# Two stacked ShuffleNet-style convolution units: x's transposes run in two row tiles of the PE array

## The chip, the cores and the metric

The kernel is one program on one core of a Trainium2 chip. The metric is the device time of one execution in microseconds (us), the median of several executions. A core has five engines that run their own instruction streams and meet at semaphores: TensorE (PE; its weight loads are shown as PEld), VectorE (DVE), ScalarE (ACT), GpSimd (POOL) and SyncE (SP), which here issues every DMA. TensorE reads SBUF and writes PSUM, which has eight banks of 512 float32 values in each of 128 partitions.

## The reference

The input x is (32, 56, 56, 512) in float32. Two identical layers follow one another, each with its own weights:

```python
h = group_conv1x1(x, w1, b1)          # 8 groups, 512 -> 128 channels
h = relu(bn(h, bn1)); h = channel_shuffle(h, 8)
h = bn(depthwise3x3(h, dw_w, dw_b), bn2); h = bn(h, bn3)
h = bn(group_conv1x1(h, w2, b2), bn4) # 8 groups, 128 -> 512 channels
x = relu(x + h)
```

All batch norms have fixed statistics, so they fold into scales and shifts.

## The kernel before

**Tiling.** An image is cut into four units of 14 rows (784 pixels); 128 units in all. In x's layout a tile has 112 pixels (two image rows) on the partitions and 512 channels behind each; a unit has seven such tiles. The unit is worked in two parts, of four tiles (448 pixels) and of three (336 pixels): `PARTS`. The 512 channels are four chunks of 128 (`CHUNKS`).

**The work of one unit.** x arrives with pixels on partitions, but the first convolution needs channels there. So `transposes` turns x on TensorE: the x tile (112 pixels by 128 channels) is the stationary operand, the identity matrix the moving one, and the result lands in PSUM banks 4 to 7, one per chunk. ScalarE copies it to `xt_sb` in pairs of banks (`x_pair`). `conv1` multiplies by w1 and lands in banks 4 and 5 for the first layer and 6 and 7 for the second; ScalarE applies relu into `h_sb` (`h_part`) and makes the first of nine depthwise taps (`tap0`); VectorE does the other eight (`tap`, one instruction each over 784 pixels). SP moves the sum to `q_sb` in another partition order (`move`, four DMAs). Then `mid_part` closes the first layer in banks 0 to 3: w2 times q, plus a bias, plus x itself, which is transposed a second time and accumulated there. ScalarE applies relu into `mid_sb` (`mid_pair`). The second layer runs in the same way from `mid_sb`, and `out_part` closes it, again in banks 0 to 3, with pixels on the partitions. Its transposes of `mid_sb` already go in two row tiles: channels 0-63 and 64-127 of a chunk are transposed by two matmuls at the same time in the two halves of the array's rows. Two row tiles that run together write to different banks, which is what the table `CROSSED = ((0, 1), (2, 3), (1, 0), (3, 2))` arranges: in each of four groups the lower half works on the first chunk of the pair and the upper half on the second; groups 2 and 3 return to the banks of groups 0 and 1, and so wait for those groups on the semaphore `o_half`. `o_filled` is raised after groups 2 and 3, when the banks of a pair are complete.

**The order.** One step handles six units at different stages at once. In step s TensorE does, in this order: `mid_part` part 0 of unit s-3; `conv1` of layer 1 for unit s-4; `out_part` part 0 of unit s-6; `transposes` part 0 of unit s; `mid_part` part 1; `transposes` part 1; `out_part` part 1; `conv1` of layer 0 for unit s. Between two of these blocks that use banks 0 to 3, ScalarE has to empty those banks: `mid_part` waits for `o_ready`, `out_part` for `mid_ready`. ScalarE follows the same order, two evacuations per block, one as soon as the first pair of banks is filled and one for the second. TensorE's stream is written out for all steps; ScalarE, VectorE and SP loop over images with four steps in the body. VectorE does 16 taps per step, in the order of `TAP_ORDER`: eight of unit s-2 or s-1 in layer 0, eight of unit s-5 or s-4 in layer 1. The first of them, (0, 6, 0), needs `h_ready[0]` of the next unit in the image, which ScalarE makes at the end of the step before. On SP a step is: load x part 0 (after `mid_filled`), move of layer 0, store part 0, load x part 1, move of layer 1, store part 1.

## Time and profile before

| quantity | value |
|---|---|
| median of 3 runs | 2095.66 us (2093.3 to 2097.47) |
| the profiled execution: its time, its span | 2091.27 us, 2089.5 us |
| PE busy | 1983.5 us, 95% |
| DVE busy | 1974.8 us, 95% |
| ACT busy | 1704.2 us, 82% |
| granted TensorE clock, mean | 0.986 |

Busy time is the time in which at least one instruction of the engine was under way. Matmuls overlap one another in the pipeline, so a busy PE says little about how much faster a block of them could be; the starts of one block and the next tell more. ACT and DVE instructions also overlap by some 0.1 us at their ends.

### The profile page before, as it was taken

The page shows a single profiled execution, that of the slowest core. Times are in us where ns is not written, and L with a number is a line of the kernel's source. Part 1 is how long each engine was busy: PE and PEld are TensorE (multiplying, and loading weights), DVE is VectorE, ACT ScalarE, POOL GpSimd, SP SyncE. Part 2 cuts the span into 40 slices and gives each one's busy share as a digit, 9 for nine tenths or more (in the row PEclk, how much of TensorE's full clock was granted, in tenths as well). Part 3 has the DMA queues.
Part 4 walks back from the last instruction along what each step waited for, and adds up shares of the span by engine and source line. Part 5 has one row for each costly group of instructions (what it writes and reads, how often), then busy time and mean ns, then how long its engine had stood idle before and what let it go on. Part 6 is the DMA issues. An engine that isn't in the chain of part 4 may idle for free.

```text
span 2089.5 us, 73809 instructions
## 1 busy us (share of the span) xinstructions
PE 1983.5 (95%) x29730; PEld 1445.6 (69%) x29730; DVE 1974.8 (95%) x2135; ACT 1704.2 (82%) x2307; POOL 6.9 (0%) x9
## 2 busy tenths in 40 slices
PE   3899999999999999999999999999999999999985
PEld 2567777777777777777777777767777767777764
DVE  4999999999999999999999999999999999999983
ACT  1788888888888888888888888888888888888863
POOL 1000000000000000000000000000000000000000
PEclk7999999999999999999999999999999999999997
DMA  5689999999999999999999999999999999999954
GB/s 116 158 246 261 257 262 262 261 256 260 263 260 260 259 259 261 259 261 257 261 263 259 257 261 259 262 256 259 261 262 256 260 260 258 262 259 260 259 161 147
DMA packets 259954, 518.12 MB, mean 248 GB/s; under 512 B 25984, under 2 KB 26240, under 8 KB 259712
## 3 DMA queue, kind: packets, MB, share of 16 engines
q1 hardware_dynamic: 259712, 514.22, 88.5%
q8 instruction: 234, 3.83, 0.8%
q14 instruction: 8, 0.07, 0.0%
HBM read 205.84 MB, written 205.52 MB: 197 GB/s over the span
## 4 chain that ended last, share of the span: by engine, by line
PE 70%; issue 9%; ACT 7%; DVE 5%; DMA 5%; SPq 2%; ACTq 0%; DVEq 0%
PE ps L319 15%; PE ps L297 14%; PE ps L351 10%; PE ps L311 9%; PE ps L341 9%; ACT out_sb L449 7%; PE ps L287 6%; DMA q_sb<-acc_sb 5%; PE ps L334 4%; DVE acc_sb L611 4%; PE ps L315 2%; SPq L217 2%; ACT h_sb L418 0%; DMA x_sb<-x 0%; ACT mid_sb L438 0%
## 5 line engine op out<-in xcount | busy, mean ns | idle before, releaser
L611 DVE SCALAR_TENSOR_TENSOR acc_sb<-h_sb,taps_sb,acc_sb 128x784 f32<-128x784 f32 x2048 | 1949.9, 1028 | 66.8 <-ACT h_sb L418 59.8
L449 ACT ACTIVATE out_sb<-ps 112x1024 f32<-112x1024 f32 (+1 forms) x512 | 441.9, 915 | 219.7 <-PE ps L351 219.7
L438 ACT ACTIVATE mid_sb<-ps 128x896 f32<-128x896 f32 (+1 forms) x512 | 394.8, 822 | 91.8 <-PE ps L319 91.8
L319 PEld LDWEIGHTS ps<-ident_sb,x_sb 112*128 112x128 f32 x3584 | 347.8, 142 | 103.8 <-issue 103.8
L287 PE MATMUL ps<-ident_sb,x_sb 112*128 112x112 f32 x3584 | 395.5, 262 | 11.2 <-DMA x_sb<-x 9.0
L319 PE MATMUL ps<-ident_sb,x_sb 112*128 112x112 f32 x3584 | 401.8, 264 | 0.0
L408 ACT COPY xt_sb<-ps 128x896 f32<-128x896 f32 (+1 forms) x512 | 392.8, 828 | 10.8 <-PE ps L287 10.5
L287 PEld LDWEIGHTS ps<-ident_sb,x_sb 112*128 112x128 f32 x3584 | 353.2, 142 | 23.5 <-issue 13.4
L418 ACT ACTIVATE h_sb<-ps,shift_c 128x448 f32<-128x448 f32 (+1 forms) x512 | 274.8, 593 | 35.2 <-PE ps L297 34.2
L311 PE MATMUL ps<-q_sb,w_sb 32*128 32x448 f32 (+1 forms) x2048 | 240.9, 538 | 42.6 <-ACT out_sb L449 21.0
L351 PE MATMUL ps<-ident_sb,mid_sb 64*112 64x64 f32 x7168 | 278.3, 225 | 0.0
L351 PEld LDWEIGHTS ps<-ident_sb,mid_sb 64*112 64x112 f32 x7168 | 238.5, 131 | 38.5 <-issue 1.2
L428 ACT ACTIVATE acc_sb<-h_sb,taps_sb 128x784 f32<-128x784 f32 x256 | 243.7, 952 | 22.6 <-DMA q_sb<-acc_sb 4.2
L341 PE MATMUL ps<-w_sb,q_sb 32*112 32x128 f32 x7168 | 242.3, 270 | 0.0
L341 PEld LDWEIGHTS ps<-w_sb,q_sb 32*112 32x112 f32 x7168 | 235.5, 174 | 6.7
L297 PE MATMUL ps<-xt_sb,w_sb 128*32 128x448 f32 (+1 forms) x2048 | 196.4, 501 | 9.4 <-DVE out_sb L598 8.3
L297 PE MATMUL ps<-mid_sb,w_sb 128*32 128x448 f32 (+1 forms) x2048 | 195.1, 499 | 0.0
L311 PEld LDWEIGHTS ps<-q_sb,w_sb 32*128 32x128 f32 x2048 | 83.6, 183 | 143.0 <-issue 85.2
L315 PE MATMUL ps<-ones_rows,bias_rows 32*128 32x448 f32 (+1 forms) x1024 | 171.3, 637 | 0.0
L334 PE MATMUL ps<-bias_wide,ones_rows 32*112 32x512 f32 (+1 forms) x1024 | 120.1, 457 | 23.2 <-DMA q_sb<-acc_sb 15.2
L334 PEld LDWEIGHTS ps<-bias_wide,ones_rows 32*112 32x112 f32 x1024 | 45.9, 169 | 111.8 <-issue 49.1
L297 PEld LDWEIGHTS ps<-xt_sb,w_sb 128*32 128x32 f32 x2048 | 53.4, 109 | 84.2 <-issue 61.1
(61 smaller groups left out, 166.3 us busy)
## 6 DMA issues: line engine op xcount, KB each, us to landing
x_sb<-x SPq DMA_DIRECT2D x128, 896.0 KB, 6.5
out<-out_sb SPq DMA_DIRECT2D x128, 896.0 KB, 4.9
q_sb<-acc_sb SPq DMA_DIRECT2D x1024, 98.0 KB, 4.5
x_sb<-x SPq DMA_DIRECT2D x128, 672.0 KB, 6.8
out<-out_sb SPq DMA_DIRECT2D x128, 672.0 KB, 5.0
out_sb<-w SPq DMA_DIRECT2D x1, 128.0 KB, 5.8
ident_sb<-ident SPq DMA_DIRECT2D x1, 64.0 KB, 1.9
out_sb<-w SPq DMA_DIRECT2D x4, 16.0 KB, 4.5
```

What stands on the lines that cost most here:

```text
L287: tr = pe.transpose(ps[:, bank + k, TILE * t:TILE * (t + 1)], x_sb[:, uv, first + t, P * c:P * (c + 1)], ident_sb[0:TILE, 0:TILE])
L297: mm = pe.matmul(ps[QUAD * c:QUAD * (c + 1), C1_BANK[n] + part, 0:b - a], w1_sb[:, n, c, :], src[:, c, a:b], start=True, stop=True)
L311: pe.matmul(ps[:, r, 0:b - a], w2_sb[rows, 0, :], q_sb[0][rows, slot, a:b], start=True, stop=False, skip_group_check=True)
L319: tr = pe.matmul(ps[:, c, TILE * t:TILE * (t + 1)], x_sb[:, uw, first + t, P * c:P * (c + 1)], ident_sb[0:TILE, 0:TILE], start=False, stop ...
L334: pe.matmul(ps[0:TILE, r, 0:P * n], ones_rows[rows, 0:TILE], bias_wide[rows, 0:n, :].rearrange("p t c -> p (t c)"), start=True, stop=False ...
L341: pe.matmul(ps[0:TILE, r, P * t:P * (t + 1)], q_sb[1][rows, slot, cut], w2_sb[rows, 1, :], start=False, stop=False, skip_group_check=True)
L351: tr = pe.matmul(ps[0:TILE, c, P * t + HALF * h:P * t + HALF * (h + 1)], mid_sb[rows, uz, c, cut], ident_sb[rows, rows], start=False, stop ...
L408: nc.scalar.copy(xt_sb[:, 2 * pair:2 * pair + 2, a:b], ps[:, bank:bank + 2, 0:b - a])\
L418: nc.scalar.activation(h_sb[n][:, r0:r0 + (b - a) // W, 1:1 + W], ps[:, C1_BANK[n] + part, 0:b - a].rearrange("p (r w) -> p r w", w=W), AC ...
L438: nc.scalar.activation(mid_sb[:, uw, 2 * pair:2 * pair + 2, a:b], ps[:, 2 * pair:2 * pair + 2, 0:b - a], ACT.Relu).then_inc(mid_ready, 1)
L449: nc.scalar.activation(dst.rearrange("p t (r c) -> p r t c", c=P), src, ACT.Relu).then_inc(o_ready, 1)
L611: nc.vector.scalar_tensor_tensor(out=total, in0=window, scalar=taps_sb[:, n, k:k + 1], in1=total, op0=ALU.mult, op1=ALU.add).then_inc(taps ...
```

## The change

Both transposes of x, in `transposes` and in `mid_part`, are done in two row tiles. Pixels 0 to 63 of a tile (`SHARES[0]`) go through the lower half of the array's rows and pixels 64 to 111 (`SHARES[1]`) through the upper half. Where one matmul had a stationary operand of 112 x 128 and a moving one of 112 x 112, there are now two, with 64 x 128 and 64 x 64, and with 48 x 128 and 48 x 48. They go through the chunks by `CROSSED`, like `out_part`, with two new semaphores, `t_half` and `mid_half`. A part of `transposes` was two calls, one per pair of banks, each with its own wait; now it is one call with four groups, and all its waits stand at its start. x's layout in SBUF, the DMAs, ScalarE's and VectorE's instructions stay.

```diff
--- before.py
+++ after.py
@@ -56,6 +56,8 @@
 
 CROSSED = ((0, 1), (2, 3), (1, 0), (3, 2))
 HALF = P // 2
+
+SHARES = (slice(0, HALF), slice(HALF, TILE))
 
 
 
@@ -140,6 +142,7 @@
 
 
         x_loaded = [[sem(f"x_loaded_{u}_{part}") for part in range(2)] for u in range(UNITS)]
+        t_half = sem("t_half")
         t_filled = sem("t_filled")
         xt_ready = sem("xt_ready")
         c1_filled = [sem(f"c1_{n}_filled") for n in range(LAYERS)]
@@ -147,6 +150,7 @@
         tap0_done = [sem(f"tap0_{n}_done") for n in range(LAYERS)]
         taps_done = [sem(f"taps{n}_done") for n in range(LAYERS)]
         q_moved = [[sem(f"q{n}_moved_{slot}") for slot in range(2)] for n in range(LAYERS)]
+        mid_half = sem("mid_half")
         mid_filled = sem("mid_filled")
         mid_ready = sem("mid_ready")
         o_half = sem("o_half")
@@ -274,19 +278,21 @@
                     mm = pe.matmul(ps[:, l, :], ones_sb, diag_4[:, C * l:C * (l + 1)], start=True, stop=True)
                 mm.then_inc(bias_spread, 1)
 
-            def transposes(v, uv, img, part, pair, bank, free):
-
-                if pair == 0:
-                    pe.wait_ge(x_loaded[uv][part], 16 * (img + 1))
-                if free is not None:
-                    pe.wait_ge(*free)
+            def transposes(v, uv, img, part, *free):
+
+                pe.wait_ge(x_loaded[uv][part], 16 * (img + 1))
+                for f in free:
+                    pe.wait_ge(*f)
                 first, n = PARTS[part]
-                for k in range(2):
-                    c = 2 * pair + k
+                for k, cs in enumerate(CROSSED):
+                    if k >= 2:
+
+                        pe.wait_ge(t_half, 4 * v + 2 * part + k - 1)
                     for t in range(n):
-                        tr = pe.transpose(ps[:, bank + k, TILE * t:TILE * (t + 1)],
-                                          x_sb[:, uv, first + t, P * c:P * (c + 1)], ident_sb[0:TILE, 0:TILE])
-                tr.then_inc(t_filled, 1)
+                        for rows, c in zip(SHARES, cs):
+                            tr = pe.transpose(ps[:, 4 + c, TILE * t + rows.start:TILE * t + rows.stop],
+                                              x_sb[rows, uv, first + t, P * c:P * (c + 1)], ident_sb[rows, rows])
+                    tr.then_inc(t_half if k < 2 else t_filled, 1)
 
             def conv1(n, part, src, ready, free):
                 pe.wait_ge(*ready)
@@ -314,13 +320,15 @@
                     rows = slice(QUAD * r, QUAD * (r + 1))
                     pe.matmul(ps[:, r, 0:b - a], bias_rows[rows, 0, P * r:P * (r + 1)], ones_rows[rows, 0:b - a],
                               start=False, stop=False, skip_group_check=True)
-                for c in range(CHUNKS):
+                for k, cs in enumerate(CROSSED):
+                    if k >= 2:
+                        pe.wait_ge(mid_half, 4 * w + 2 * part + k - 1)
                     for t in range(n):
-                        tr = pe.matmul(ps[:, c, TILE * t:TILE * (t + 1)],
-                                       x_sb[:, uw, first + t, P * c:P * (c + 1)], ident_sb[0:TILE, 0:TILE],
-                                       start=False, stop=True, is_transpose=True, skip_group_check=True)
-                    if c % 2 == 1:
-                        tr.then_inc(mid_filled, 1)
+                        for rows, c in zip(SHARES, cs):
+                            tr = pe.matmul(ps[:, c, TILE * t + rows.start:TILE * t + rows.stop],
+                                           x_sb[rows, uw, first + t, P * c:P * (c + 1)], ident_sb[rows, rows],
+                                           start=False, stop=True, is_transpose=True, skip_group_check=True)
+                    tr.then_inc(mid_half if k < 2 else mid_filled, 1)
 
             def out_part(s, u, i, part, free):
                 z, uz, slot = s - LAG_OUT, (u - LAG_OUT) % UNITS, (u - LAG_OUT) % 2
@@ -372,17 +380,18 @@
                 if late:
                     out_part(s, u, i, 0, (mid_ready, 4 * w + 2) if mid else (o_ready, 4 * z))
                 if here:
-                    transposes(s, u, i, 0, 0, 4, (h_ready[0], 2 * s) if active(s, 1) else None)
+                    free = []
+                    if active(s, 1):
+                        free.append((h_ready[0], 2 * s))
                     if back:
-                        free = (h_ready[1], 2 * v + 2)
-                    else:
-                        free = (xt_ready, 4 * s) if active(s, 1) else None
-                    transposes(s, u, i, 0, 1, 6, free)
+                        free.append((h_ready[1], 2 * v + 2))
+                    elif active(s, 1):
+                        free.append((xt_ready, 4 * s))
+                    transposes(s, u, i, 0, *free)
                 if mid:
                     mid_part(s, u, i, 1, (o_ready, 4 * z + 2) if late else (mid_ready, 4 * w + 2))
                 if here:
-                    transposes(s, u, i, 1, 0, 4, (xt_ready, 4 * s + 1))
-                    transposes(s, u, i, 1, 1, 6, (xt_ready, 4 * s + 2))
+                    transposes(s, u, i, 1, (xt_ready, 4 * s + 2))
                 if late:
                     out_part(s, u, i, 1, (mid_ready, 4 * w + 4) if mid else (o_ready, 4 * z + 2))
                 if here:
```

The stream of TensorE in `mid_part` part 0 of a step in the middle of the program, up to the first `conv1` behind it. `ps` is the PSUM tensor, the shape that of the result. Before:

```order
L315 MATMUL ps<-ones_rows,bias_rows 128x448 x4
L319 MATMUL ps<-ident_sb,x_sb 128x112 x16
L297 MATMUL ps<-mid_sb,w1_sb 32x448 [waits xt_ready,mid_ready]
L297 MATMUL ps<-mid_sb,w1_sb 32x448 x3
L297 MATMUL ps<-mid_sb,w1_sb 32x336 [waits mid_ready]
```

And now the start of the block, up to the first wait on the new semaphore (L321 and L328 are the lines L315 and L319 of before):

```order
L321 MATMUL ps<-ones_rows,bias_rows 128x448 x4
L328 MATMUL ps<-ident_sb,x_sb 128x64
L328 MATMUL ps<-ident_sb,x_sb 128x48
...
L328 MATMUL ps<-ident_sb,x_sb 128x64 [waits mid_half]
L328 MATMUL ps<-ident_sb,x_sb 128x48
```

Sixteen matmuls became 32, in 16 pairs, and the ninth pair and the thirteenth wait for the group two before. The same place in `transposes` part 0, behind `out_part` part 0. Before, a wait per pair of banks:

```order
L287 MATMUL ps<-ident_sb,x_sb 128x112 [waits h0_ready,x_loaded_2_0]
L287 MATMUL ps<-ident_sb,x_sb 128x112 x7
L287 MATMUL ps<-ident_sb,x_sb 128x112 [waits h1_ready]
L287 MATMUL ps<-ident_sb,x_sb 128x112 x7
L311 MATMUL ps<-q0_sb,w2_sb 128x336 [waits o_ready]
```

Now (L293 is L287 of before, L317 is L311):

```order
L293 MATMUL ps<-ident_sb,x_sb 128x64 [waits h1_ready,h0_ready,x_loaded_3_0]
L293 MATMUL ps<-ident_sb,x_sb 128x48
...
L293 MATMUL ps<-ident_sb,x_sb 128x64 [waits t_half]
L293 MATMUL ps<-ident_sb,x_sb 128x48
...
L317 MATMUL ps<-q0_sb,w2_sb 128x336 [waits o_ready]
```

The wait for `h1_ready`, which stood in the middle of the block, stands at its head, and the block has two waits on `t_half` inside.

## Rows read from the trace of the kernel before

**Rows 1.** The page: the span.
```profile
span 2089.5 us, 73809 instructions
```

**Rows 2.** Windows, 100 to 2000 us: busy us of an engine, (x instructions), granted clock.
```profile
100.00:2000.00 1900.00, 1863.24 (x28277) 1361.20 (x28279) 1855.35 (x1953) 1616.69 (x2192) 0.00 (x0) 1.00 0.93 259
```

**Rows 3.** Page, costliest groups: count, busy us, mean ns, idle before and releaser.
```profile
L611 DVE SCALAR_TENSOR_TENSOR acc_sb<-h_sb,taps_sb,acc_sb 128x784 f32<-128x784 f32 x2048 | 1949.9, 1028 | 66.8 <-ACT h_sb L418 59.8
L319 PEld LDWEIGHTS ps<-ident_sb,x_sb 112*128 112x128 f32 x3584 | 347.8, 142 | 103.8 <-issue 103.8
L351 PEld LDWEIGHTS ps<-ident_sb,mid_sb 64*112 64x112 f32 x7168 | 238.5, 131 | 38.5 <-issue 1.2
```

**Rows 4.** Timeline, DVE: start us, length us, engine, line, count, [idle before].
```profile
1003.49 30.37 DVE L611 SCALAR_TENSOR_TENSOR acc_sb<-h_sb,taps_sb,acc_sb 128x784 f32<-128x784 f32 x32 [0.28 <-ACT h_sb L418]
```

**Rows 5.** Timeline, PE matmuls, one step of the steady state.
```profile
1003.08 0.98 PE L311 MATMUL ps<-q_sb,w_sb 32*128 32x448 f32 x5
...
1004.24 1.75 PE L319 MATMUL ps<-ident_sb,x_sb 112*128 112x112 f32 x16
1005.92 1.52 PE L297 MATMUL ps<-mid_sb,w_sb 128*32 128x448 f32 x16
1007.38 0.49 PE L334 MATMUL ps<-bias_wide,ones_rows 32*112 32x512 f32 x4
...
1008.67 1.16 PE L351 MATMUL ps<-ident_sb,mid_sb 64*112 64x64 f32 x32
1009.76 1.75 PE L287 MATMUL ps<-ident_sb,x_sb 112*128 112x112 f32 x16
1011.74 0.85 PE L311 MATMUL ps<-q_sb,w_sb 32*128 32x336 f32 x8 [0.22 <-ACT out_sb L449]
...
1012.67 1.37 PE L319 MATMUL ps<-ident_sb,x_sb 112*128 112x112 f32 x12
1013.88 1.31 PE L287 MATMUL ps<-ident_sb,x_sb 112*128 112x112 f32 x12
1015.12 0.43 PE L334 MATMUL ps<-bias_wide,ones_rows 32*112 32x384 f32 x4
...
1016.14 0.99 PE L351 MATMUL ps<-ident_sb,mid_sb 64*112 64x64 f32 x24
1017.06 1.52 PE L297 MATMUL ps<-xt_sb,w_sb 128*32 128x448 f32 x16
1018.66 0.66 PE L311 MATMUL ps<-q_sb,w_sb 32*128 32x448 f32 x4
```

**Rows 6.** Timeline, ACT evacuations of the same step, in pairs.
```profile
1005.35 1.73 ACT L438 ACTIVATE mid_sb<-ps 128x896 f32<-128x896 f32 x2 [0.47 <-PE ps L319]
...
1009.74 1.94 ACT L449 ACTIVATE out_sb<-ps 112x1024 f32<-112x1024 f32 x2 [0.56 <-PE ps L351]
1011.57 1.72 ACT L408 COPY xt_sb<-ps 128x896 f32<-128x896 f32 x2
1013.50 1.35 ACT L438 ACTIVATE mid_sb<-ps 128x672 f32<-128x672 f32 x2 [0.22 <-PE ps L319]
...
1017.00 1.51 ACT L449 ACTIVATE out_sb<-ps 112x768 f32<-112x768 f32 x2 [0.91 <-PE ps L351]
```

**Rows 7.** Timeline, weight loads at the head of block L319.
```profile
1004.24 0.20 PEld L319 LDWEIGHTS ps<-ident_sb,x_sb 112*128 112x128 f32 x2 [0.47 <-issue]
```

**Rows 8.** Timeline, weight loads at the head of block L351.
```profile
1008.67 0.18 PEld L351 LDWEIGHTS ps<-ident_sb,mid_sb 64*112 64x112 f32 x4
```

**Rows 9.** Timeline, all engines, 1000 to 1034 us: layer 1's move on SP.
```profile
1014.72 2.48 SPq L217 DMA_DIRECT2D q_sb<-acc_sb  x4
```

**Rows 10.** The page, DMA issues: count, KB each, us from issue to landing.
```profile
q_sb<-acc_sb SPq DMA_DIRECT2D x1024, 98.0 KB, 4.5
```

**Rows 11.** Waits: waiter, releaser, us in total, times, longest us.
```profile
PE ps L334 <- DMA q_sb<-acc_sb: 15.2, 13, 4.5
```

## The prediction, made before the changed kernel ran

> **What bounds the kernel now.** I first read the windows, to know the steady state. From 100 to 2000 us the clock is 1.00 and VectorE does 1953 taps [rows 2]: one tap in 1900 / 1953 = 0.973 us, a step of 16 taps in 15.57 us. Then VectorE by itself: 32 taps with no gap last 30.37 us, and the last of them counts with its whole 1.03 us [rows 3, 4], so a tap follows the one before by (30.37 - 1.03) / 31 = 0.9465 us, and 16 take 15.14 us. VectorE therefore loses only 15.57 - 15.14 = 0.43 us in a step. What it waits for is ScalarE's `h_sb`, 59.8 of its 66.8 us [rows 3], thus the end of TensorE's step. So VectorE is a floor close beneath, and the loop of TensorE and ScalarE is the present limit.
>
> That loop I read from the block starts in one step [rows 5], cut at each first matmul into banks 0 to 3 (3.08 stands for 1003.08):
> - Q1, `mid_part` 0 to `out_part` 0: 3.08 to 7.38, 4.30 us
> - Q2, `out_part` 0 to `mid_part` 1: 7.38 to 11.74, 4.36 us
> - Q3, `mid_part` 1 to `out_part` 1: 11.74 to 15.12, 3.38 us
> - Q4, `out_part` 1 to the next `mid_part` 0: 15.12 to 18.66, 3.54 us
>
> The sum is 15.58 us. Now I ask of each quarter what ends last, TensorE's own stream or ScalarE's evacuation [rows 6]. In Q2 it is ScalarE: its pair of evacuations ends at 9.74 + 1.94 = 11.68, TensorE starts 0.06 us later, and the row itself says that it sat idle for ScalarE. In Q1 ScalarE is done at 5.35 + 1.73 = 7.08, 0.30 before TensorE gets there: TensorE ends it. In Q3 ScalarE is done at 13.50 + 1.35 = 14.85, TensorE at 15.12: TensorE ends it. In Q4 ScalarE is done at 18.51 and would release at 18.57, TensorE starts at 18.66, and no transposes of x lie there.
>
> **The change part by part.** Removed are per step 56 matmuls of 112 columns: blocks of 16 (L319 and L287, 5.92 - 4.24 = 1.68 us for the first) and of 12 (1.21 and 1.24 us) [rows 5]. Added are 56 pairs of 64 and 48 columns in two row tiles. The nearest row is L351, which has the same count of pairs, four groups and the same two inner waits: 16 pairs take 9.76 - 8.67 = 1.09 us and 12 take 17.06 - 16.14 = 0.92 us, up to the next block [rows 5].
>
> One thing differs: L351 loads 112 columns of weights per matmul, the new blocks 128. How long a load holds the array is seen at the head of a block, where nothing hides it. L319's first two loads span 0.20 us and one lasts 0.142 [rows 3, 7], so the second starts 0.06 after the first; in L351 two per row tile span 0.18, one lasts 0.131, so 0.05 [rows 3, 8]. A pair of L351 takes 1.09 / 16 = 0.068 us with all that its block needs at its ends and inner waits, and by the difference of the two block sizes (1.09 - 0.92) / 4 = 0.043 us without it; a load of 0.05 fits beside. With a load of 0.06 the pair may be paced by the load rather than by the 64 columns; I charge 0.003 us more per pair, 0.071. Bounds for a pair, all included: 0.068, if the wider load hides wholly, and 0.105 (1.68 / 16, L319), if the row tiles bring nothing and the two shares stream one behind the other, 112 columns as today.
>
> The Trainium skill, "TensorE: Matmul & The Clock Gate", section LDWEIGHTS, prices a load at its columns over 1.2 GHz, which would be 107 ns for 128 columns whatever the rows. By that, the pair would be paced by its load and the whole change a loss, as in rival 2. The trace disagrees: L319's matmuls follow each other in 0.105 us with restart and drain included, and its second load starts after 0.06.
>
> Block by block the TensorE time falls by 0.59 twice and by 0.29 and 0.32: 1.8 us a step if nothing else counted. But evacuation counts. The crossed groups give the first pair of banks after 12 of 16 pairs, not after half; in L351 ScalarE starts 9.74 - 8.67 = 1.07 us behind the block's start, and 17.00 - 16.14 = 0.86 in the small part. Today behind L319 it starts after 5.35 - 4.24 = 1.11 and 13.50 - 12.67 = 0.83. So ScalarE starts as late as today, and each quarter can shrink only down to ScalarE's chain:
> - Q1: 1.16 (L311 to L319) + 1.07 + 12 x 0.003 + 1.73 + 0.06 = 4.06; TensorE's own 1.16 + 1.14 + 1.46 (`conv1`) = 3.76. New 4.06, gain 0.24.
> - Q2: 4.36, gain 0. The faster `transposes` part 0 only makes TensorE wait longer, 0.22 + 0.54 = about 0.8 us.
> - Q3: 0.93 + 0.86 + 9 x 0.003 + 1.35 + 0.06 = 3.23; TensorE's own 0.93 + 0.96 + 0.96 = 2.85. `transposes` part 1 now waits at its head for both copies of part 0, done at 11.57 + 1.72 = 13.29, that is 1.55 into the quarter, and it starts 1.89 into it: no stall. New 3.23, gain 0.15.
> - Q4: 3.54, gain 0.
>
> The new loop is 15.19 us, 0.39 us shorter. The windows give today's average as 15.57, so the loop would run at 15.18, and VectorE's floor is 15.14. What is late next is both at once. Two lanes that are so near to each other lose a little to each other; I take 15.20, a gain of 0.37 us a step.
>
> The other edits. The wait for `h_ready[1]` moves to the head of `transposes` part 0; ScalarE makes those two evacuations ahead of its pair at 9.74, which itself starts before `transposes` at 9.76 [rows 5, 6]: nothing. The waits on `t_half` and `mid_half` are inside the 1.09 and 0.92 us. Behind such a wait stands all of TensorE's stream, but nobody reads a bank before its fourth group in either case. SP's x loads wait for `mid_filled` and go out up to 0.6 us earlier, and layer 1's move behind them too; it frees nothing that waits today. ScalarE, VectorE and the DMAs have the same instructions. The program has 14336 more TensorE instructions, weight loads included, at the rate that L351 shows now: no cost.
>
> Steps 6 to 127 run all stages: 122 x 0.37 = 45 us. The six steps before and six after have parts of the blocks: 0 to 12 x 0.39 = 5 us, taken as 1. From the profiled execution's 2091.3 us (span 2089.5 [rows 1] and 1.8 around it) I take 46 and get 2045; the median of the runs is 4.4 us above that execution, so the forecast is 2050 us. At the most, VectorE without a wait: 122 x 0.43 = 52, and the 5 of the ends, gives 2039.
>
> **The rivals.**
> 1. *The gain is only partly there (D).* TensorE arrives at `out_part` 0 earlier against layer 1's move. Today the four DMAs are issued from 1014.72 to 1017.20 and land 4.5 us later, 1021.7 [rows 9, 10]; the next `out_part` 0 begins at 7.38 + 15.58 = 1022.96. It has 1.26 us of slack, and the move goes out with TensorE's `mid_part` 1, so it comes earlier together with it; but 13 waits there, 15.2 us in all with the ramps, show that some transfers are late already [rows 11]. If each step lost half of its gain to them, 23 us are left: 2073.
> 2. *The pair is slower than in L351 (B, C).* On the path lie 12 pairs of Q1 and 9 of Q3, so the whole gain of 0.39 us is gone when a pair takes 0.39 / 21 = 0.019 us more than I charge, 0.090 us. That is the point from which it decides; at 0.090 the time is 2096, no change. If the two row tiles do not overlap, a pair takes L319's 0.105, 0.037 above L351's, and the crossed order remains: Q1 becomes 4.02 + 12 x 0.037 = 4.46, Q3 by TensorE's own 0.93 + 2 x (0.92 + 12 x 0.037) = 3.66; with Q2 and Q4 the loop is 16.02, 0.44 longer: 122 x 0.44 = 54, so 2150 us, slower. For it: 48 rows beside 64, and 128 columns of weights in a 64-row tile, occur in no row. Against it: L351 runs its pairs at the same time with a width of 112.
> 3. *The clock.* TensorE will stand idle for up to 0.8 us twice or three times in a step. Its granted clock is 1.00 between 100 and 2000 us [rows 2], the level of 2.4 GHz, with half of a step, 7.8 of 15.58 us, in transposes [rows 5]. Were it to fall to 1.2 GHz for long stretches, the 1.46 us of each `conv1` and the products in front would near double: over 5 us a step, far beyond 2200. The idle pieces are short, so I give it little.
>
> The Trainium skill, same page, section "PE-mode transpose", says that transposes do not count as busy for the clock in the way matmuls do. By that, the shorter transposes change little in what counts, and the idle time replaces transposes, not products; the trace agrees so far, as the clock is full in spite of them.
>
> **How the numbers follow.** Forecast as worked out, 0.68, by itself 2040 to 2062. Partly there (rival 1), 0.10, 2055 to 2085. Pair between 0.075 and 0.090 us, 0.12, 2062 to 2100. Slower, 0.10: rival 2 beyond its point with 0.08, the clock with 0.02. A change under 0.2% (4 us) can't be told from none. Faster by more than that: 0.68 + 0.10 + 0.07 = 0.85; same 0.05; slower 0.10. The range is 2040 to 2090: it leaves out the slower cases, the top of the middle one and the very bottom.
>
> **What the profile after would show.** L328 blocks of 16 pairs should last 1.1 us and of 12 pairs 0.95 to the next block; ScalarE's L438 should start about 1.1 and 0.9 us behind them. TensorE's idle time at `mid_part` 1 should grow from 0.2 to about 0.8 us, with new idle of about 0.3 us ahead of both `out_part`, put down to L438 of before. VectorE's wait for `h_sb` should shrink from 60 us to some 10 to 20, its tap stay at 0.9465. The step should be 15.2 us and the clock 1.00. I am wrong if a block of 16 pairs takes over 1.2 us, if VectorE's taps get longer, or if a wait for `q_sb` shows in most steps.

## The result: slower, 2120.5 us, though the quiet step is as short as forecast

The changed kernel takes 2120.51 us (median of 4, 2115.45 to 2127.81) against 2094.48 for the kernel before in the same comparison; the ratio is 1.0118, with a 95% interval of 1.01 to 1.0135. The forecast was 2050.

The page of its profile (2124.19 us, span 2121.7). The lines are first the span, busy times and the code transfers of section 3, then groups as in [rows 3]: count, busy us, mean ns, idle before and releaser. L620 is VectorE's tap (L611 before), L328 the transposes in `mid_part` (L319), L317 and L342 the first matmuls of `mid_part` and `out_part` (L311, L334).

```profile
span 2121.7 us, 88145 instructions
...
PE 1807.5 (85%) x36898; PEld 1280.3 (60%) x36898; DVE 1974.4 (93%) x2135; ACT 1693.8 (80%) x2307; POOL 6.9 (0%) x9
...
q8 instruction: 290, 4.75, 1.1%
...
L620 DVE SCALAR_TENSOR_TENSOR acc_sb<-h_sb,taps_sb,acc_sb 128x784 f32<-128x784 f32 x2048 | 1949.6, 1030 | 99.1 <-ACT h_sb L427 88.5
...
L317 PE MATMUL ps<-q_sb,w_sb 32*128 32x448 f32 (+1 forms) x2048 | 245.3, 544 | 122.9 <-ACT out_sb L458 108.8
L328 PEld LDWEIGHTS ps<-ident_sb,x_sb 64*128 64x128 f32 (+1 forms) x7168 | 262.0, 140 | 120.9 <-issue 119.2
```

TensorE is busy 176 us less than the 1983.5 of before, so the row tiles do what they say; but VectorE, whose tap lasts as long as ever, waits for `h_sb` 88.5 us instead of 59.8 [rows 3]. TensorE's code now comes in 290 transfers of 16 KB; before there were 234.

The windows between 100 and 2000 us give the step: 1928 taps instead of 1953 [rows 2], so 16 x 1900 / 1928 = 15.77 us. The clock is 0.99, no longer 1.00.

```profile
100.00:2000.00 1900.00, 1665.23 (x34620) 1181.84 (x34620) 1830.71 (x1928) 1586.28 (x2165) 0.00 (x0) 0.99 0.92 256
```

Yet a quiet step is short. This is its timeline, PE and ACT as in [rows 5, 6], and SP's move of layer 1 as in [rows 9].

```profile
1207.37 1.03 PE L317 MATMUL ps<-q_sb,w_sb 32*128 32x448 f32 x8
...
1209.65 1.73 ACT L447 ACTIVATE mid_sb<-ps 128x896 f32<-128x896 f32 x2 [0.60 <-PE ps L328]
...
1211.52 0.49 PE L342 MATMUL ps<-bias_wide,ones_rows 32*112 32x512 f32 x4 [0.29 <-ACT mid_sb L447]
...
1213.88 1.94 ACT L458 ACTIVATE out_sb<-ps 112x1024 f32<-112x1024 f32 x2 [0.47 <-PE ps L359]
...
1215.88 0.85 PE L317 MATMUL ps<-q_sb,w_sb 32*128 32x336 f32 x8 [0.87 <-ACT out_sb L458]
...
1216.81 1.05 PE L328 MATMUL ps<-ident_sb,x_sb 64*128 64x64 f32 x24
1217.69 1.01 PE L293 MATMUL ps<-ident_sb,x_sb 48*128 48x48 f32 x24
1217.71 1.35 ACT L447 ACTIVATE mid_sb<-ps 128x672 f32<-128x672 f32 x2 [0.29 <-PE ps L328]
...
1218.54 2.79 SPq L221 DMA_DIRECT2D q_sb<-acc_sb  x4
...
1219.12 0.44 PE L342 MATMUL ps<-bias_wide,ones_rows 32*112 32x384 f32 x4 [0.42 <-ACT mid_sb L447]
...
1222.66 0.99 PE L317 MATMUL ps<-q_sb,w_sb 32*128 32x448 f32 x5
1223.83 1.24 PE L328 MATMUL ps<-ident_sb,x_sb 64*128 64x64 f32 x32
1224.94 1.73 ACT L447 ACTIVATE mid_sb<-ps 128x896 f32<-128x896 f32 x2 [0.40 <-PE ps L328]
1224.99 1.52 PE L303 MATMUL ps<-mid_sb,w_sb 128*32 128x448 f32 x16
```

The quarters are 4.15, 4.36, 3.24 and 3.54 us, 15.29 in all, against 15.58 before. A block of 16 pairs takes 1224.99 - 1223.83 = 1.16 us. So 15.77 - 15.29, about half a microsecond a step or 60 us in all, is lost in steps that are not quiet; it is rather more, since both steps shown are the longest kind (number 5 has the mean). The waits between 100 and 2000 us (waiter, releaser: us in total, times, longest) name two things:

```profile
PE ps L342 <- DMA q_sb<-acc_sb: 42.4, 52, 2.6
PE ps L328 <- issue: 12.0, 9, 3.2
PE ps L293 <- issue: 2.6, 2, 1.5
PE ps L317 <- issue: 2.5, 2, 1.5
PE ps L321 <- issue: 2.1, 2, 1.7
```

The first is layer 1's `q_sb`, late in 52 steps (6.3 us in 11 steps before, in the same stretch). The others are stalls in which TensorE waited for nothing that the profile shows; before, there was none. The longest of them, in the timeline:

```profile
1541.97 0.34 PE L328 MATMUL ps<-ident_sb,x_sb 64*128 64x64 f32 x3
...
1545.54 1.41 PE L328 MATMUL ps<-ident_sb,x_sb 48*128 48x48 f32 x21 [3.23 <-issue]
...
1548.62 1.49 PE L349 MATMUL ps<-w_sb,q_sb 32*112 32x128 f32 x24
```

TensorE stops after three matmuls of a block, 3.23 us long, and goes on in the middle of it. A code transfer of 16 KB ran from 1542.95 to 1544.02, after 10 us without one, though they come each 7 us in the mean; the one before it had taken 2.8 us instead of the median of 1.25. TensorE went on 1.5 us behind the end of the transfer. And then L349 takes 1.49 us for what otherwise takes 0.82: the windows show the clock. The columns are as in [rows 2].

```profile
1541.90:1545.50 3.60, 0.41 (x7) 0.20 (x3) 3.60 (x5) 0.69 (x1) 0.00 (x0) 0.94 0.83 271
1545.50:1552.00 6.50, 6.46 (x101) 5.68 (x105) 1.70 (x2) 3.33 (x5) 0.00 (x0) 0.51 0.62 154
1552.00:1560.00 8.00, 7.71 (x159) 4.88 (x152) 6.54 (x7) 6.82 (x11) 0.00 (x0) 1.00 0.78 207
```

It stood at full speed, fell to half (0.51, the 1.2 GHz level) in the last 0.4 us of the stall (hence the 0.94), and was back at 2.4 GHz 6.8 us after the fall. The granted clock falls 11 times between 100 and 1950 us, 55 us at half speed in all; before, never. Nine of the falls come within 2.2 us of a stall of this kind, the shortest of 0.38 us, and two at the end of long waits for `q_sb` (2.5 and 1.9 us).

### The profile page after: what moved, and what is told of

The parts are those of the page before. It is cut to its first block, busy times and chain, and to the rows that moved or that the text cites. A ratio compares the mean times of both kernels' runs of the same rounds, so it can differ in the third digit from the quotient of the medians.

```text
span 2121.7 us, 88145 instructions
## 1 busy us (share of the span) xinstructions
PE 1807.5 (85%) x36898; PEld 1280.3 (60%) x36898; DVE 1974.4 (93%) x2135; ACT 1693.8 (80%) x2307; POOL 6.9 (0%) x9
## 4 chain that ended last, share of the span: by engine, by line
PE 35%; issue 22%; DMA 14%; DVE 12%; ACT 11%; SPq 5%; ACTq 1%; DVEq 0%
DMA q_sb<-acc_sb 14%; DVE acc_sb L620 11%; PE ps L359 7%; PE ps L349 6%; PE ps L328 5%; PE ps L317 5%; ACT out_sb L458 5%; ACT mid_sb L447 4%; SPq L221 4%; PE ps L303 4%; PE ps L342 4%; PE ps L293 2%; ACT h_sb L427 1%; PE ps L321 1%; DMA x_sb<-x 0%
## 5 line engine op out<-in xcount | busy, mean ns | idle before, releaser
L620 DVE SCALAR_TENSOR_TENSOR acc_sb<-h_sb,taps_sb,acc_sb 128x784 f32<-128x784 f32 x2048 | 1949.6, 1030 | 99.1 <-ACT h_sb L427 88.5
L317 PE MATMUL ps<-q_sb,w_sb 32*128 32x448 f32 (+1 forms) x2048 | 245.3, 544 | 122.9 <-ACT out_sb L458 108.8
L328 PEld LDWEIGHTS ps<-ident_sb,x_sb 64*128 64x128 f32 (+1 forms) x7168 | 262.0, 140 | 120.9 <-issue 119.2
L328 PE MATMUL ps<-ident_sb,x_sb 48*128 48x48 f32 (+1 forms) x7168 | 299.3, 231 | 12.0 <-issue 12.0
L293 PE MATMUL ps<-ident_sb,x_sb 64*128 64x64 f32 (+1 forms) x7168 | 289.7, 229 | 18.9 <-DMA x_sb<-x 9.4
L359 PE MATMUL ps<-ident_sb,mid_sb 64*112 64x64 f32 x7168 | 284.1, 228 | 0.0
L293 PEld LDWEIGHTS ps<-ident_sb,x_sb 64*128 64x128 f32 (+1 forms) x7168 | 265.7, 142 | 24.6 <-issue 21.4
L359 PEld LDWEIGHTS ps<-ident_sb,mid_sb 64*112 64x112 f32 x7168 | 244.0, 134 | 39.3 <-issue 3.8
L349 PE MATMUL ps<-w_sb,q_sb 32*112 32x128 f32 x7168 | 252.5, 276 | 0.0
L349 PEld LDWEIGHTS ps<-w_sb,q_sb 32*112 32x112 f32 x7168 | 248.5, 179 | 4.8
L342 PE MATMUL ps<-bias_wide,ones_rows 32*112 32x512 f32 (+1 forms) x1024 | 122.7, 467 | 125.8 <-ACT mid_sb L447 69.0
L317 PEld LDWEIGHTS ps<-q_sb,w_sb 32*128 32x128 f32 x2048 | 84.8, 184 | 215.8 <-ACT out_sb L458 122.8
L303 PE MATMUL ps<-xt_sb,w_sb 128*32 128x448 f32 (+1 forms) x2048 | 201.3, 512 | 12.4 <-DVE out_sb L607 8.3
L342 PEld LDWEIGHTS ps<-bias_wide,ones_rows 32*112 32x112 f32 x1024 | 49.1, 173 | 218.3 <-DMA q_sb<-acc_sb 131.8
L321 PE MATMUL ps<-ones_rows,bias_rows 32*128 32x448 f32 (+1 forms) x1024 | 174.5, 642 | 2.1 <-issue 2.1
```

Of the source, the lines that this page charges most:

```text
L293: tr = pe.transpose(ps[:, 4 + c, TILE * t + rows.start:TILE * t + rows.stop], x_sb[rows, uv, first + t, P * c:P * (c + 1)], ident_sb[rows, ...
L303: mm = pe.matmul(ps[QUAD * c:QUAD * (c + 1), C1_BANK[n] + part, 0:b - a], w1_sb[:, n, c, :], src[:, c, a:b], start=True, stop=True)
L317: pe.matmul(ps[:, r, 0:b - a], w2_sb[rows, 0, :], q_sb[0][rows, slot, a:b], start=True, stop=False, skip_group_check=True)
L328: tr = pe.matmul(ps[:, c, TILE * t + rows.start:TILE * t + rows.stop], x_sb[rows, uw, first + t, P * c:P * (c + 1)], ident_sb[rows, rows], ...
L342: pe.matmul(ps[0:TILE, r, 0:P * n], ones_rows[rows, 0:TILE], bias_wide[rows, 0:n, :].rearrange("p t c -> p (t c)"), start=True, stop=False ...
L349: pe.matmul(ps[0:TILE, r, P * t:P * (t + 1)], q_sb[1][rows, slot, cut], w2_sb[rows, 1, :], start=False, stop=False, skip_group_check=True)
```

## The experiments

Theories at the start: F, TensorE's written-out code comes too late; Q, layer 1's moves come too late; C, the shorter transposes leave TensorE too idle for its clock. The table gathers what the runs gave. "Stalls" are TensorE's waits for nothing shown and "late q" its waits for `q_sb`, both between 100 and 2000 us (us, times); "falls" counts falls of the clock between 100 and 1950 us; the step is 16 x 1900 over the taps of the window, which takes in a little of the program's last, incomplete steps. Stalls, late q and falls are of one profiled execution each, the time of a kernel is the median of 4 to 10. m1 stands for the move of layer 1 first.

| kernel | median us | ratio to before, 95% | step us | stalls | late q | falls |
|---|---|---|---|---|---|---|
| before | 2094 to 2098 | 1 | 15.57 | none | 6.3, 11 | 0 |
| changed | 2120.5 | 1.0118 (1.01 to 1.0135) | 15.77 | 20.4, 16 | 42.4, 52 | 11 |
| 1 mid_part alone | 2084.7 | 0.9944 (0.992 to 0.9968) | 15.45 | 3.8, 5 | 40.3, 56 | 2 |
| 2 transposes alone | 2083.2 | 0.9932 (0.9911 to 0.9952) | 15.45 | 1.7, 2 | 12.6, 16 | 0 |
| 3 changed, few stores | 2061.0 | 0.9826 (0.9809 to 0.9842) | 15.29 | 3.8, 7 | 3.5, 4 | 3 |
| 4 changed, m1 | 2087.8 | 0.995 (0.9928 to 0.9973) | 15.47 | 19.9, 26 | none | 11 |
| 5 mid_part alone, m1 | 2055.8 | 0.9812 (0.9789 to 0.9835) | 15.32 | 2.7, 4 | 1.9, 4 | 0 |
| 6 transposes alone, m1 | 2076.3 | 0.9906 (0.9886 to 0.9926) | 15.37 | 3.5, 4 | none | 0 |
| 7 as 4, tiled filler | 2150.3 | 1.0253 (1.0214 to 1.0293) | 15.98 | 57.0, 48 | none | 23 |
| 8 before, m1 | 2088.4 | 0.9965 (0.9955 to 0.9975) | 15.52 | 0.5, 1 | none | 0 |
| 9 as 4, full-array filler | 2100.6 | 1.002 (0.9998 to 1.0043) | 15.59 | 20.8, 27 | none | 7 |
| 10 as 5, tiny matmuls | 2139.7 | 1.021 (1.0189 to 1.0232) | 15.92 | 0.4, 1 | none | 0 |
| 11 as 7, few stores | 2068.9 | 0.9874 (0.9843 to 0.9905) | 15.35 | 11.2, 12 | none | 3 |
| 12 as 4, less code | 2059.2 | 0.9814 (0.9792 to 0.9836) | 15.30 | 8.1, 8 | 1.3, 3 | 3 |

### 1 and 2. Each half of the change alone

The edit of 1 takes `transposes` and its calls back to the kernel before, that of 2 the transposes in `mid_part`.

> The row tiles in mid_part alone; transposes as before. Both theories have the same quiet step: on ScalarE's chain, quarters of 4.06, 4.36, 3.23 and 3.54 us, 15.2 us. Theory F (TensorE's stream is written out, its code comes by DMA, and the changed kernel asks for it faster than it comes while the DMA engines are full): half of the added instructions, so stalls of TensorE with nothing to wait for become rare and the time is 2048 to 2070 us. Theory C (the clock falls because the shorter transposes leave TensorE too idle, 0.9 us ahead of part 1 of mid_part): that idle piece goes back to 0.2 us, the clock stays at 1.00 between 100 and 2000 us. Theory Q (layer 1's moves to q come late because the loop is shorter): the loop is as short as in the changed kernel, so the waits for q_sb stay as long, some 40 us between 100 and 2000, and the time is above 2085.

> The row tiles in transposes alone; mid_part as before. The quiet step has quarters of 4.30, 4.36, 3.17 and 3.54 us, 15.37 us: without stalls 2071 us. Theory F: half of the added instructions, as many as with mid_part alone, few stalls: 2068 to 2080. Theory C: the idle piece ahead of mid_part 1 is as in the changed kernel, so clock drops stay: above 2085. Theory Q: the loop is shortened by half, the waits for q_sb about 20 us, 2075 to 2090.

Either half is faster than before, both together are slower: that alone says that the loss is no property of one tiled block by itself. With `mid_part` alone the stalls all but go, as F has it, and the waits for q stay at 40 us, as Q has it; the time, 2084.7, is Q's (above 2085) within its error and well above F's range. The idle piece has gone and so have most falls (2 of 11 are left; C had none). With the transposes alone, the idle piece is there (TensorE waits 102 us in all for `out_sb`) and the clock never falls: C in its plain form is out. The time, 2083.2, is in Q's range and above F's; the waits for q are 12.6 us, where Q had put 20.

### 3. Fewer stores

Five of the seven tiles of the output are left out:

```diff
-sp.dma_start(out_v[z][:, t:t + n, :], out_sb[0:TILE, slot, t:t + n, :]).then_inc(stored[slot][part], 16)
+sp.dma_start(out_v[z][:, t:t + 1, :], out_sb[0:TILE, slot, t:t + 1, :]).then_inc(stored[slot][part], 16)
```

> The changed kernel, but only the first tile of each part of the output is stored, 2 of 7 tiles, so some 36% of the DMA bytes are gone. Theory F and theory Q both hang on full DMA engines: the stalls and the late q_sb go, TensorE stays at full clock and the time is 2040 to 2050, the 15.2 us step in every step. Theory C (too little work for the clock by itself, with nothing late): TensorE's stream is the same and the idle ahead of mid_part 1 too, so drops stay and the time stays above 2090.

The same TensorE stream with less load on the DMA engines (0.73 busy instead of 0.92; 372 MB instead of 519, so 28% of the bytes are gone and not 36%):

```profile
100.00:2000.00 1900.00, 1691.73 (x35537) 1202.60 (x35532) 1885.87 (x1988) 1627.57 (x2222) 0.00 (x0) 1.00 0.73 188
```

Stalls, late q and falls nearly vanish at once, and the step is 15.29 us. F and Q both hang on busy DMA engines, C by itself is refuted again. The time, 2061, is 11 us above the range given: the 1988 taps make a step of 15.29 us, with 3.8 us of stalls, 3.5 us of late q and three falls still in it.

### 4. The move of layer 1 ahead of the load of x

SP's order in the second half of a step was load, move, store; now it is move, load, store.

```diff
 for part in range(2):
-    fetch(part)           # wait for mid_filled, load x
+    if part == 0: fetch(0)
     ...                   # wait for the taps, move
+    if part == 1: fetch(1)
     ...                   # wait for o_ready, store
```

> The changed kernel, with SP's move of layer 1 issued ahead of the load of part 1 of x instead of behind it, so about 1 us earlier, and ahead of 672 KB in the DMA rings. Theory Q: the waits for q_sb at out_part go (from 42 us between 100 and 2000 to below 10) and with them most of the clock drops: 2045 to 2070. Theory F: the stalls that end 1.2 to 2 us behind a code transfer stay, among them those put down to q_sb, and the time stays within 1% of the changed kernel's, 2100 to 2130.

The waits for q are gone, from 42.4 us to none, and 33 us of the time with them (2120.5 to 2087.8): Q is a cost of its own. But the stalls are as before, and so are the 11 falls; the waits of the window:

```profile
PE ps L334 <- issue: 14.4, 14, 2.5
PE ps L299 <- issue: 4.1, 8, 1.8
```

(L334 and L299 are the tiled transposes here.) All 8 gaps of TensorE over 0.95 us in the steady state end 1.4 to 1.9 us behind the end of a code transfer, which come each 7 us. By chance fewer than one gap in ten would end there. Each of the 11 falls stands within 2.5 us of a stall, the shortest of 0.46 us. Neither theory's range held the whole; both causes are there.

### 5, 6 and 8. The order on SP with each half, and with none

> Row tiles in mid_part alone, and SP's move of layer 1 ahead of the load of part 1. If three things cost the changed kernel its gain, late q (taken away by the order on SP), code that comes late (half of the added instructions here) and a clock that drops after such a stall because TensorE is idle 0.9 us a step ahead of part 1 of mid_part (0.2 us here), all three are gone: a step of 15.28 us nearly throughout, clock at 1.00 from 100 to 2000 us, 2056 to 2068 us. If the order on SP brings nothing here, 2080 to 2088 as with mid_part alone.

> Row tiles in transposes alone, and the move of layer 1 first. The quiet step was 15.39 us with transposes alone; without late q it stays so: 2070 to 2080 us, and at most one or two clock drops, as with transposes alone, though TensorE is idle 0.9 us a step ahead of part 1 of mid_part. If that idle piece alone tipped the clock, there would be ten drops and more and the time would be over 2085.

> The kernel before, with the move of layer 1 first. Its loop has 1.26 us of slack for q, and its waits for q_sb at out_part come to 6.3 us between 100 and 2000 us, the steps with a late q to a few us in all. So 2088 to 2096 us, hardly a gain: if it were much faster, below 2085, the order on SP would be worth something by itself, and not through the change.

Numbers 6 and 8 came as expected, and 5 but for 0.2 us under its range. Number 5 leaves no work out, and at 2055.8 us it beats both kernels (0.981 of the one before). Its window, and the start of `out_part` part 0 in five steps one behind the other:

```profile
100.00:2000.00 1900.00, 1823.63 (x32204) 1306.64 (x32204) 1881.61 (x1984) 1628.53 (x2223) 0.00 (x0) 1.00 0.89 262
...
1003.67 0.49 PE L346 MATMUL ps<-bias_wide,ones_rows 32*112 32x512 f32 x4 [0.29 <-ACT mid_sb L450]
...
1018.88 0.49 PE L346 MATMUL ps<-bias_wide,ones_rows 32*112 32x512 f32 x4 [0.30 <-ACT mid_sb L450]
...
1034.08 0.49 PE L346 MATMUL ps<-bias_wide,ones_rows 32*112 32x512 f32 x4 [0.21 <-ACT mid_sb L450]
...
1049.29 0.49 PE L346 MATMUL ps<-bias_wide,ones_rows 32*112 32x512 f32 x4 [0.29 <-ACT mid_sb L450]
...
1064.58 0.49 PE L346 MATMUL ps<-bias_wide,ones_rows 32*112 32x512 f32 x4 [0.29 <-ACT mid_sb L450]
```

Nothing disturbs these four steps, and they take 60.91 / 4 = 15.23 us in the mean. In the kernel before the same block starts at 1007.38 [rows 5] and, four steps on, here:

```profile
1069.52 0.49 PE L334 MATMUL ps<-bias_wide,ones_rows 32*112 32x512 f32 x4
```

That makes 62.14 / 4 = 15.54 us. Quiet steps differ by up to 0.2 us in a pattern of four, and the 15.58 and 15.29 of the timelines are the longest of theirs.

The order on SP brings 9 us to the kernel before, 7 to the transposes alone, 29 to `mid_part` alone and 33 to the full change: it is worth most where `mid_part` is tiled, so where the loop is shortest. Number 6 has the idle piece in every step (104 us in all) and not one fall.

### 7, 9 and 10. More work or more code

Number 7 issues the first group of `transposes` part 0 three times over, 9 has four 128-row matmuls of 448 columns ahead of it, and 10 adds 20 matmuls of one column to number 5.

```diff
-                    for t in range(n):
+                    for t in (list(range(n)) * 3 if part == 0 and k == 0 else range(n)):   # 7
```
```diff
+                if part == 0 and active(v, LAG_C1):                                        # 9
+                    for c in range(CHUNKS):
+                        pe.matmul(ps[QUAD * c:QUAD * (c + 1), 4, 0:448], w1_sb[:, 1, c, :],
+                                  mid_sb[:, (v - LAG_C1) % UNITS, c, 0:448], start=True, stop=True)
```
```diff
+    for _ in range(12):   # 10, behind conv1 of layer 1; 8 more ahead of transposes part 0
+        pe.matmul(ps[0:QUAD, 4, 500:501], w1_sb[:, 1, 0, :], ident_sb[:, 0:1], start=True, stop=True)
```

> The changed kernel with the move of layer 1 first (2087.8 us), and the first group of transposes part 0 issued three times over, so 16 more matmuls a step in the place where TensorE is idle for ScalarE; the result is the same. Theory C (a stall makes the clock drop because TensorE has little work around it): the twelve drops between 100 and 2000 us fall to three or fewer, and the time to 2060 to 2075, though there is more code. Theory F alone (code that comes late is the whole cost): 32 more instructions a step, more stalls than the eight of before, the time over 2090.

> The changed kernel with the move of layer 1 first (2087.8 us), and four more 128-row matmuls of 448 columns a step, 0.38 us, ahead of transposes part 0, where TensorE otherwise waits for ScalarE; their result is overwritten. Eight more instructions a step instead of the 32 of the tiled filler, which took the time to 2150. Theory C (thin work makes the clock drop after a stall): the twelve drops between 100 and 2000 us become four or fewer, 2065 to 2078 us. Theory F alone (stalls from late code, each of which drops the clock whatever is around it): about as many stalls and drops as without, or some more, 2085 to 2100.

> Row tiles in mid_part alone and the move of layer 1 first (2055.8 us), and 20 tiny matmuls a step (one column, 40 instructions with their weight loads, about 0.5 us of TensorE) put where it has 0.2 to 0.3 us to spare; the step may grow by 0.1 to 0.2 us, 12 to 24 us in all. Theory F: with 40 instructions more a step, of the 56 by which the full change differs, stalls with nothing to wait for appear, five or more over 0.9 us between 100 and 2000, and the time is 2075 or more. If instead the tiled transposes themselves make the stalls, there are none as before and the time stays within the grown step, 2056 to 2080.

(The falls between 100 and 1950 us, which the texts before 7 and 9 put at twelve, are 11.) Number 7 fills most of the idle piece (0.3 to 0.4 us of it are left) and is the slowest of all: 57 us of stalls instead of 20, 23 falls instead of 11.

```profile
PE ps L299 <- issue: 27.6, 21, 3.0
PE ps L334 <- issue: 17.0, 18, 1.8
PE ps L323 <- issue: 9.1, 6, 2.3
```

27 of its 28 gaps over 0.95 us end 1.2 to 1.7 us behind a code transfer. TensorE had more work and less idle time, and each of the 23 falls stands within 2.6 us of a stall, so the falls follow the stalls and not the idle piece. Number 9, with full-array work instead, has the stalls of number 4 and 7 falls instead of 11, but its step grew by some 0.1 us: at 2100.6 us no gain either, 0.6 us above the range of F alone and far from C's. That looks as if full-array work made a fall a little rarer; one pair of kernels doesn't settle it.

Number 10 missed. Each of its 20 matmuls stands twice in the profile (38274 matmuls in all against 33314 in number 5, so 40 more a step), and with their weight loads that makes 80 instructions more and not 40; likewise number 9 has 16 more and not eight. The tiny matmuls took 0.67 us for 16 and more behind `conv1`, so the step went to 15.92 us and the kernel to 2139.7, outside both ranges. And with 301 code transfers, as many as the kernels that stall, it has one stall of 0.4 us: what the text before it had put for the case that the tiled transposes themselves make the stalls. So the mean rate of code is not the measure. Nor is a short burst of it: between 100 and 1950 us TensorE starts up to 246 matmuls and weight loads in 5 us and 327 in 7 us here, and up to 232 and 320 in number 4, which stalls. Two differences from number 4 are that `transposes` isn't tiled and that TensorE never waits for ScalarE; whether either saves it, no run says.

### 11. The filler with few stores

> The kernel with the tiled filler (2150 us, some 30 stalls), but 2 of 7 tiles of the output stored. If late code is late because its transfers stand behind the data of x, q and the output in full DMA engines, the stalls go: fewer than five over 0.9 us, few clock drops, 2055 to 2070 us. If TensorE simply asks for more code than one queue can bring, the stalls stay: over 2110.

Five of the seven tiles of the output are left out again.

```profile
100.00:2000.00 1900.00, 1750.56 (x37416) 1261.17 (x37417) 1878.73 (x1981) 1624.72 (x2218) 0.00 (x0) 1.00 0.65 187
```

TensorE's stream is that of number 7, 37416 matmuls in the window, the most of any kernel; with the DMA engines at 0.65 the stalls fall from 57.0 to 11.2 us and the time from 2150 to 2069. Six stalls over 0.9 us are left, not fewer than five, yet the verdict is clear: most of the lateness comes from the load of data on the DMA engines, and not from more code than its queue could bring.

### 12. The full change with less code

The products of q and w2 in `out_part` are left out; one wide matmul per bank stands in their place:

```diff
-                for t in range(n):
-                    cut = slice(TILE * (first + t), TILE * (first + t + 1))
-                    for r in range(CHUNKS):
-                        rows = slice(QUAD * r, QUAD * (r + 1))
-                        pe.matmul(ps[0:TILE, r, P * t:P * (t + 1)], q_sb[1][rows, slot, cut], w2_sb[rows, 1, :], ...)
+                cut = slice(TILE * first, TILE * (first + 1))
+                for r in range(CHUNKS):
+                    rows = slice(QUAD * r, QUAD * (r + 1))
+                    pe.matmul(ps[0:TILE, r, 0:P * n], q_sb[1][rows, slot, cut],
+                              bias_wide[rows, 0:n, :].rearrange("p t c -> p (t c)").bitcast(F32), ...)
```

> The changed kernel with the move of layer 1 first (2087.8 us), with the products of q and w2 in out_part replaced by one wide matmul per bank and part, which leaves most of that sum out: about the same TensorE time in four pieces instead of 28, so some 80 fewer instructions a step, fewer than the kernel before has more than compensated. The tiled transposes, the idle piece of 0.9 us ahead of part 1 of mid_part and all DMA traffic stay. If late code is the cause, both of the stalls and through them of the clock drops: no more than 4 us of stalls with nothing to wait for (19.9 us in the kernel it is built on), at most two drops, 2050 to 2064 us. If the tiled transposes or the idle piece cause them, they stay and the time is above 2078.

```profile
100.00:2000.00 1900.00, 1692.17 (x30604) 1068.40 (x30598) 1885.07 (x1987) 1626.92 (x2220) 0.00 (x0) 0.99 0.88 262
```

Tiled blocks, idle piece and DMA traffic are those of number 4, and TensorE is busy for the same 1692 us (1692.77 there); the window has 30604 matmuls instead of 35280. The time falls by 29 us to 2059.2. Stalls of 8.1 us and three falls remain, more than I expected, but less than half. Some 2 us of the 29 are the block's own: undisturbed steps last 15.10, 15.27, 15.17 and 15.26 us in turn here, and 15.10, 15.29, 15.20 and 15.29 in number 4. With 251 code transfers it asks for less code than numbers 5 and 6 (263 each), yet stalls for longer (8.1 us against 2.7 and 3.5). So less code makes the stalls fewer, but the two tiled blocks together seem to have a share in them that the amount of code doesn't explain.

## Why the prediction was wrong

**What held.** The limit was read rightly: TensorE's and ScalarE's loop, with VectorE's floor beneath. VectorE's tap stayed as it was. The pair is as forecast: 1.16 us for 16 up to the next block (1.14 forecast) and 0.88 for 12 (0.96). ScalarE starts 1.11 and 0.90 us behind the block's start (1.1 and 0.9). Q2, Q3 and Q4 came at 4.36, 3.24 and 3.54 (4.36, 3.23, 3.54), and TensorE's idle time in Q2 at 0.87 (0.8). Of the rivals, the slower pair and missing overlap did not occur.

**Step "0.06 from ScalarE's end to TensorE's start", in Q1.** It was taken from L311 and holds there: 1213.88 + 1.94 = 1215.82, L317 at 1215.88. Ahead of part 0 of `out_part` it is 1209.65 + 1.73 = 1211.38 to 1211.52, 0.14; that instruction waits for two semaphores, layer 1's move and then `mid_ready`. Q1 is 4.15, not 4.06, in three steps of four. In the mean the quiet step is 15.23 us (number 5), not 15.20: 122 x 0.03 = 4 us. This term was a little small, and it isn't what made the forecast wrong.

**Step "layer 1's move comes earlier together with it", and rival 1.** The place was right, the working was not. The first of the four DMAs does go out 0.3 us earlier within the step (7.02 us behind `out_part` 0 instead of 7.34), but issuing the four takes 2.79 us instead of 2.48, so the last is out as late as before: 9.81 us behind `out_part` 0 (1211.52 to 1218.54 + 2.79), 9.82 before (1007.38 to 1017.20 [rows 5, 9]). But the next `out_part` 0 comes 0.3 us sooner. Of 15.58 - 9.82 = 5.76 us for the landing, 15.29 - 9.81 = 5.48 are left, and a landing takes 4.6 us as a median. I took the 1.26 us of slack for a fixed amount and ignored its spread; with the DMA engines 0.93 busy [rows 2], a column that I did not use at all, 52 of the steps are late. Cost, from experiment 4: 33 us, where rival 1 had put 23 with a chance of 0.10. Number 8 says that the kernel before paid 9 us of this kind too.

**Step "14336 more TensorE instructions, at the rate that L351 shows now: no cost".** This is the main failure. L351 showed that one block can be issued that fast, not that the code of a step with three kinds of such blocks arrives in time. Experiments 7, 11 and 12 show that the amount of code and the load on the DMA engines both decide how long TensorE stalls, against 19.9 us in number 4: more code, 57.0 us of stalls; the same stream with less data traffic, 11.2; the same tiled blocks with less code, 8.1. With the ends of the stalls 1.2 to 1.9 us behind a code transfer, code that comes late is the reading that fits, and number 10 is the run that it doesn't explain. Cost, from 4 to 12: 29 us less the block's own 2, so 27, stalls and clock together.

**Rival 3, the clock.** It was priced as a long fall, over 5 us a step, caused by idle time in each step. Experiments 2 and 6 have the idle time without a fall. What happens is a short fall beside a stall: 55 us at half speed in all, part of the 27 us and, in the changed kernel itself, of what late q costs. Of the Trainium skill's rule, that transposes count less for the clock ("TensorE: Matmul & The Clock Gate", section "PE-mode transpose"), the runs neither show nor refute the mechanism. Number 9's seven falls against 11 point its way. In number 1, with `transposes` untiled, eight waits of 1.3 to 1.8 us for q passed without a fall, but so did nine in the changed kernel, so this says nothing of tiling: where in the step TensorE stops may count as well, and no run separates these.

The sum: 2050 + 4 + 33 + 27 = 2114, measured 2120.5. The 6 us left over are the stalls and falls that remain in number 12. The terms are differences between runs, so that they add up is no check by itself. The range ended at 2090 because late q was priced alone and at less than it cost, and late code had no price at all.

**What stays open.** In the kernels with late q, most of TensorE's gaps over 0.95 us at L342 also end 1.2 to 2.0 us behind a code transfer (13 of 18 in the changed kernel). A 16 KB code transfer takes one DMA engine for 0.9 to 2.8 us, 1.25 as a median, so it may be what holds back the last part of a move; this was only argued. Open too is why number 10, with as much code, has next to no stall, and what the second tiled block adds in number 12: how far ahead code is brought can't be read from these traces.

## What to carry to other kernels

Making a block faster by splitting its instructions asks for more code in less time. Where TensorE's stream is written out and the DMA engines are nearly full (the kernels here that stalled most had a share of 0.86 to 0.92), look at the "instruction" queue and the DMA share before trusting a rate that one short block shows; here half of the split, in the place where it shortened the chain, was better than all of it. When a step is made shorter, write down for each transfer the time from its issue to its use within the new step and compare it with the spread of landings, not with the mean slack; a move that is waited for belongs ahead of a load that is not.

## What the runs showed of the hardware

- A stall with nothing to wait for ends 1.2 to 1.9 us behind the end of a 16 KB code transfer: 27 of 28 gaps in number 7, 8 of 8 in number 4.
- In kernels with both transposes tiled the granted clock fell from the 2.4 GHz level to 1.2 GHz beside stalls of 0.4 to 3.2 us (0.39, 0.44 and 0.74 in number 3), and stayed there for 3.4 or 6.8 us, once for 10.2 (number 7). In number 1 it fell twice, with a wait of 4.0 us and a stall of 1.5. In numbers 2 and 6 TensorE was idle 0.9 us in every step and it never fell.
- Two row tiles with 128 columns of weights each and 64 and 48 columns moving run at nearly the pace of two with 112 and 64: 1.16 against 1.09 us for 16 pairs, up to the next block.
- Ahead of `out_part` part 0, which waits for layer 1's move and then for `mid_ready`, TensorE starts 0.14 us after ScalarE's end (65 steps of the changed kernel); ahead of part 1, which waits for `mid_ready` alone, 0.05 us (107 steps). Where the move was the last to come it starts 0.05 us after its landing, so two waits by themselves don't make the difference; what does wasn't tested.
- 16 matmuls of one column behind one another, with 128 x 32 weights, took 0.67 us in the profile: 0.04 us apiece. They are eight in the program: a float32 matmul that is no transpose stands twice in the profile, a transpose once (number 10).
